# Building the next product's X inside gate's second pass, and scaling differences in layer norm

### What is the reference?

```python
x = x + 0.5 * ffn(layernorm(x), w12, b12, w3, b3)
x = x + attn(layernorm(x), Wq, Wk, Wv, Wo)
x = x + 0.5 * ffn(layernorm(x), w12, b12, w3, b3)

def layernorm(x, eps=1e-5):
    m = mean(x, -1); v = var(x, -1)
    return (x - m) / sqrt(v + eps)

def ffn(x, w12, b12, w3, b3):          # 4096 -> 2 x 4096 -> 4096
    x1, x2 = split(x @ w12.T + b12, 2, -1)
    return (silu(x1) * x2) @ w3.T + b3

def attn(x, Wq, Wk, Wv, Wo):           # 32 heads, 8 key heads, D = 128
    # softmax over the heads of one token, rotary factors on q and k
    return heads(x @ Wq, x @ Wk, x @ Wv) @ Wo
```

### What does the change do?

- After a gate product X is built in another way (`p.built`, for w3A and w3C). In gate's second pass the products silu * gate of block C11 go straight to xs0 (they are A), those of C12 to the first part of xs3 (they are B); neither is stored. The stored blocks D and C are loaded into xs3 and xs4 near the start of the second pass, and `next_x` makes T2 and T4 from them per column block. At the boundary only D is loaded again, into xs1, and T1 = D - T2, T3 = T2 - A.
- In layer norm D - B and C - A are taken from the raw blocks ahead of the statistics' use. A and B are centred and scaled, the two differences only scaled; D and C follow by sums.
- In every product but the first, the weight sums of unit 7 stand amid the X sums instead of behind them.

Counters of semaphores are left out of the diff.

```diff
--- before.py
+++ after.py
@@ -67,6 +67,8 @@
     nfin = 0
     loads = []
     for p in projs:
+
+        p.built = bool(projs.index(p)) and projs[projs.index(p) - 1].kind == "gate"
 
         p.stat = p.kind == "res" and p is not projs[-1]
         p.units, p.blocks, p.loads = [], [], []
@@ -184,8 +186,9 @@
                 b.last = u.g == 1 and u.j == p.J - 1
                 if p.kind == "gate":
                     b.y = nfin % 2
-                    yst[b.y] += 1
-                    b.yst = yst[b.y]
+                    b.ybefore = yst[b.y]
+                    if u.g == 1:
+                        yst[b.y] += 1
                     n["a1"] += 2
                     b.a1 = n["a1"]
                 elif p.kind == "res":
...
@@ -382,6 +412,10 @@
         def chunks(k):
 
             return block4(k).rearrange("p (k c n) -> p k c n", k=2, c=8)
+
+        def bchunk(j):
+
+            return xs[3][:, 512 * (j % 12):512 * (j % 12) + 512]
 
         def mov(u, name):
 
@@ -675,7 +709,7 @@
                         sy.dma_start(out=xn[p.name][1, 0], in_=block4(4)).then_inc(xst[1], 16)
                     else:
                         o = projs[q - 1]
-                        sy.wait_ge(mm, o.nmm)
+                        sy.wait_ge(mm, o.at[(2, o.J - 1)].mm1 if p.built else o.nmm)
                         if o.kind == "gate":
                             sy.wait_ge(yst[0], 16 * o.yst[0])
                             sy.wait_ge(yst[1], 16 * o.yst[1])
@@ -687,9 +721,17 @@
 
                                 for r in range(6):
                                     sy.wait_ge(rst[r], 16 * o.rld[r])
-                        for k, (kh, T) in ((0, (0, 0)), (1, (0, 1)), (3, (1, 1)), (4, (1, 0))):
-                            sy.dma_start(out=block4(k), in_=xn[p.name][kh, T]
-                                         ).then_inc(xl[k], 16)
+                        if p.built:
+
+                            sy.dma_start(out=block4(1), in_=xn[p.name][1, 1]
+                                         ).then_inc(xl[1], 16)
+
+                            sy.wait_ge(dF, projs[q - 1].nF)
+                        else:
+                            for k, (kh, T) in ((0, (0, 0)), (1, (0, 1)), (3, (1, 1)),
+                                               (4, (1, 0))):
+                                sy.dma_start(out=block4(k), in_=xn[p.name][kh, T]
+                                             ).then_inc(xl[k], 16)
                     nu = len(p.units)
                     for s in range(nu + 5):
                         u = p.units[s] if s < nu else None
@@ -764,12 +806,23 @@
                                     ).then_inc(zst[b.zb], 16)
                         elif p.kind == "gate":
                             for b in p.by.get(s - 3, []):
+                                if b.g == 2:
+                                    continue
                                 sy.wait_ge(dF, b.F)
                                 sy.dma_start(
                                     out=gatedst[p.name][b.h, b.T].rearrange(
                                         "p (k c n) -> p k c n", k=2, c=8)[:, b.j % 2, b.j // 2],
                                     in_=gbuf(b, 2)
                                 ).then_inc(yst[b.y], 16)
+                            if s == p.n1 + 2:
+
+                                sy.wait_ge(yst[0], 16 * p.yst[0])
+                                sy.wait_ge(yst[1], 16 * p.yst[1])
+                                sy.wait_ge(mm, p.at[(4, p.J - 1)].mm1)
+                                sy.dma_start(out=block4(3), in_=gatedst[p.name][1, 1]
+                                             ).then_inc(xl[3], 16)
+                                sy.dma_start(out=block4(4), in_=gatedst[p.name][1, 0]
+                                             ).then_inc(xl[4], 16)
                         else:
                             for b in p.by.get(s - 2, []):
                                 sy.wait_ge(dF, b.F)
@@ -866,10 +919,15 @@
                             if u.i == 1:
                                 if p.ln:
                                     t.wait_ge(dX, p.dxA)
+                                elif p.built:
+                                    o = projs[q - 1]
+                                    t.wait_ge(dF, o.by[o.at[(2, o.J - 1)].s][0].F)
                                 else:
                                     t.wait_ge(xl[0], 16 * p.xl[0])
                             elif u.i == 5:
                                 t.wait_ge(dX, p.dxT1)
+                            elif u.i == 4 and p.built:
+                                t.wait_ge(dG, 3 * projs[q - 1].ng)
                             elif u.i == 4:
                                 t.wait_ge(dX, p.dxT4)
                             elif u.i == 6:
@@ -1195,12 +1253,40 @@
                     v.wait_ge(dZ, u.Z)
                     v.tensor_add(z[:, :], zb[ZB6][:, :], z[:, :]).then_inc(dU, 1)
 
+            def next_x(v, p, j):
+
+                n = 3 * (p.ng - p.J + j)
+                if j == 0:
+                    v.wait_ge(xl[3], 16 * p.xln[0])
+                    v.wait_ge(xl[4], 16 * p.xln[1])
+                v.wait_ge(dF, p.by[p.at[(3, j)].s][0].F)
+                t2, t4 = (chunks(k)[:, j % 2, j // 2] for k in (3, 4))
+                v.tensor_sub(t2, t2, bchunk(j)).then_inc(dG, 1)
+                v.wait_ge(dG, n + 1)
+                v.tensor_add(t2, t2, chunks(0)[:, j % 2, j // 2]).then_inc(dG, 1)
+                v.wait_ge(dG, n + 2)
+                v.tensor_sub(t4, t4, t2).then_inc(dG, 1)
+
             def finals(v, p, b):
                 if p.kind == "gate":
                     v.wait_ge(af1, b.a1)
-                    if b.yst > 1:
-                        v.wait_ge(yst[b.y], 16 * (b.yst - 1))
-                    v.tensor_mul(gbuf(b, 2), gbuf(b, 0), gbuf(b, 1)).then_inc(dF, 1)
+                    if b.g == 1:
+                        if b.ybefore:
+                            v.wait_ge(yst[b.y], 16 * b.ybefore)
+                        v.tensor_mul(gbuf(b, 2), gbuf(b, 0), gbuf(b, 1)).then_inc(dF, 1)
+                    elif b.nm == "C11":
+
+                        v.wait_ge(mm, p.at[(1, p.J - 1)].mm1)
+                        v.tensor_mul(chunks(0)[:, b.j % 2, b.j // 2], gbuf(b, 0), gbuf(b, 1)
+                                     ).then_inc(dF, 1)
+                    else:
+                        v.wait_ge(mm, p.at[(6, p.J - 1)].mm1)
+                        v.tensor_mul(bchunk(b.j), gbuf(b, 0), gbuf(b, 1)).then_inc(dF, 1)
+                        if b.j >= 2:
+                            next_x(v, p, b.j - 2)
+                        if b.j == p.J - 1:
+                            next_x(v, p, b.j - 1)
+                            next_x(v, p, b.j)
                 elif p.kind == "res":
                     v.wait_ge(dU, b.U)
                     v.wait_ge(rld[b.r], 16 * b.rld)
@@ -1218,47 +1304,85 @@
                 v.tensor_sub(sub(k, 2), sub(k, 6), sub(k, 1)).then_inc(dX, 1)
 
             def build_x(v, p, q):
+                if p.built:
+                    o = projs[q - 1]
+                    v.wait_ge(xl[1], 16 * p.xl[1])
+                    v.wait_ge(dG, 3 * o.ng)
+
+                    v.tensor_sub(block4(1), block4(1), block4(3)).then_inc(dX, 1)
+                    sub_blocks(v, 1, p.dxT1r)
+
+                    v.wait_ge(mm, o.nmm)
+                    v.tensor_sub(block4(2), block4(3), block4(0)).then_inc(dX, 1)
+                    sub_blocks(v, 2, p.dxT3r)
+                    weights(v, p, p.at[(7, 0)])
+                    sub_blocks(v, 3, p.dxT3)
+                    return
                 if p.ln:
-                    d0 = p.dxstat - 4
+                    for k in (1, 3, 0, 4):
+                        v.wait_ge(xg[k], 16 * p.nxst)
+                    if q == 0:
+                        v.wait_ge(pst, 32)
+
+                    v.tensor_sub(block4(2), block4(3), block4(1)).then_inc(dX, 1)
+                    v.tensor_sub(block4(4), block4(4), block4(0)).then_inc(dX, 1)
                     v.wait_ge(aX, p.ax + 2)
                     v.wait_ge(pst, projs[q - 1].npst if q else 32)
                     for T in range(2):
                         v.tensor_mul(var[T], mu[:, 512 * T:512 * T + 512],
                                      mu[:, 512 * T:512 * T + 512]).then_inc(dX, 1)
                     for T in range(2):
-                        v.wait_ge(dX, d0 + T + 1)
+                        v.wait_ge(dX, p.dxdif + T + 1)
                         v.scalar_tensor_tensor(var[T], B_SQ[T][:, :], EPS, var[T], ALU.add,
                                                ALU.subtract).then_inc(dX, 1)
                     v.wait_ge(aX, p.ax + 6)
-                    n = p.dxstat
-                    for k, T in ((0, 0), (1, 1), (3, 1), (4, 0)):
-                        v.wait_ge(xg[k], 16 * p.nxst)
+                    m_ = [mu[:, 512 * T:512 * T + 512].rearrange("p (o n) -> p o n", o=1
```

(94 more changed lines are left out.)

### Where does the old version spend its time?

The page is one execution under the profiler, slowest core; times in us unless marked ns, Lnnn a source line. Parts: engine busy times, 40 slices in busy tenths (PEclk is TensorE's granted clock), DMA queues, the critical chain, the costliest instruction groups (busy, mean ns, idle before and its releaser), DMA issues.

```text
span 4075.3 us, 70695 instructions; the slowest of 8 cores (4029.4 to 4075.3 us)
## 1 busy us (share of the span) xinstructions
PE 3269.5 (80%) x25184; PEld 2389.2 (59%) x25184; DVE 2497.8 (61%) x2981; ACT 1419.5 (35%) x3171; POOL 206.9 (5%) x424
## 2 busy tenths in 40 slices
PE   4499998893997728999765499782899999958987
PEld 1366666772665616676664266561666667845766
DVE  2765566775565666666555556566555557756667
ACT  3133333551433412333323133341333334522333
POOL 0000000000000000000001000000000000000000
PEclk8799999996999969999885699996999999979999
DMA  8377777894888995777995588898355558975798
GB/s 136 93 151 154 159 148 184 207 210 143 188 179 230 229 212 122 159 165 182 212 216 165 150 189 181 227 242 192 88 118 126 117 120 226 219 200 135 173 238 259
DMA packets 215573, 717.76 MB, mean 176 GB/s; under 512 B 18880, under 2 KB 76224, under 8 KB 160192
## 3 DMA queue, kind: packets, MB, share of 16 engines
q0 software_dynamic: 51264, 381.80, 49.2%
q1 hardware_dynamic: 163968, 331.45, 24.4%
HBM read 816.04 MB, written 182.45 MB: 245 GB/s over the span
## 4 chain that ended last, share of the span: by engine, by line
PE 59%; DMA 20%; DVE 9%; issue 5%; ACT 4%; SPq 1%; another core or an unknown queue 0%; DVEq 0%; ACTq 0%; POOL 0%; POOLq 0%
PE bk L806 37%; PE bk L901 21%; DMA x<-xs 3%; DMA xs<-x 2%; ACT fin L1084 1%; DMA xs<-qd 1%; DMA zb<-u_w3A 1%; DMA xs<-xn_w3C 1%; DMA xs<-xin 1%; DMA zb<-p_qkv 1%; ACT fin L1082 1%; DMA zb<-u_qkv 1%; DMA out<-xs 1%; DVE raw L1159 1%; DMA xs<-xn_wo 1%
## 5 line engine op out<-in xcount | busy, mean ns | idle before, releaser
L901 PE MATMUL bk<-xs,raw 128*128 128x512 f16 x4352 | 975.4, 383 | 142.9 <-DVE xs L1245 67.6
L901 PEld LDWEIGHTS bk<-xs,raw 128*128 128x128 f16 x4352 | 428.8, 99 | 640.3 <-issue 163.8
L806 PE MATMUL bk<-xs,raw 128*128 128x256 f16 x4896 | 627.3, 280 | 147.9 <-DVE wla L1114 74.2
L806 PE MATMUL bk<-xs,wlb 128*128 128x256 f16 x5440 | 662.2, 274 | 47.3 <-ACT e1b L1047 47.2
L806 PE MATMUL bk<-xs,wla 128*128 128x256 f16 x5440 | 659.9, 274 | 48.4 <-ACT e1a L1047 48.2
L806 PE MATMUL bk<-xs,wsum 128*128 128x256 f16 x3264 | 419.4, 280 | 295.7 <-DVE xs L1218 156.9
L806 PEld LDWEIGHTS bk<-xs,raw 128*128 128x128 f16 x4896 | 488.6, 100 | 222.7 <-issue 154.9
L806 PEld LDWEIGHTS bk<-xs,wlb 128*128 128x128 f16 x5440 | 532.0, 99 | 136.8 <-issue 65.1
L806 PEld LDWEIGHTS bk<-xs,wla 128*128 128x128 f16 x5440 | 529.8, 98 | 138.1 <-issue 68.0
L806 PEld LDWEIGHTS bk<-xs,wsum 128*128 128x128 f16 x3264 | 326.5, 100 | 372.5 <-issue 300.0
L1139 DVE TENSOR_TENSOR wsum<-raw 128x4096 f16<-128x4096 f16 x44 | 100.8, 2291 | 236.5 <-PE bk L806 236.5
(11 more groups left out here) (127 smaller groups left out, 3510.3 us busy)
## 6 DMA issues: line engine op xcount, KB each, us to landing
raw<-w POOLq DMA_DIRECT2D x168, 1024.0 KB, 10.7
raw<-s_w12A POOLq DMA_DIRECT2D x48, 1024.0 KB, 7.3
raw<-wqkv POOLq DMA_DIRECT2D x48, 1024.0 KB, 11.4
raw<-wo POOLq DMA_DIRECT2D x32, 1024.0 KB, 11.4
raw<-s_w3A POOLq DMA_DIRECT2D x24, 1024.0 KB, 9.3
s_w12A<-raw SPq DMA_DIRECT2D x16, 1024.0 KB, 8.3
x<-fin SPq DMA_DIRECT2D x32, 512.0 KB, 6.4
x<-xs SPq DMA_DIRECT2D x32, 512.0 KB, 8.0
```

The lines of the kernel that those rows point to most:

```text
L806: r = t.matmul(ps, wt[:, woff + 128 * c:woff + 128 * c + 128], mv[:, c], start=(first and c == 0), stop=(c == 7), skip_group_check=not first)
L901: r = t.matmul(ps, W[:, o:o + 128], xb[:, kk, c], start=(kk == 0 and c == 0), stop=(kk == 1 and c == 7))
```

### What were the times without the change?

| | |
|---|---|
| time, median of 3 runs | 4067.82 us (4052.22 to 4075.66) |
| the profiled execution | 4077.33 us, slowest core's span 4075.3 us |
| spans of the 8 cores | 4029.4 to 4075.3 us |
| mean granted TensorE clock | 0.909 to 0.913 |
| busy on the slowest core | PE 3269.5 us (80%), VectorE 2497.8 (61%), ScalarE 1419.5 (35%) |
| chain that ended last | PE 59%, DMA 20%, VectorE 9%, issue 5%, ScalarE 4% |
| TensorE waits for X sums (L1218) | 156.9 us in 5 waits, longest 46.0 |
| TensorE waits for weight sums in wlb (L1114) | 157.7 us in 23 waits |
| TensorE waits for the scaled A (L1245) | 67.6 us in 3 waits |
| TensorE waits for A loaded, at w3A and at w3C | 29.9 and 23.7 us |
| one sum of whole X blocks, 128 x 8192 (L1253) | 4426 ns |
| centring or scaling half a block, 128 x 4096 (L1242, L1245) | 2287, 2284 ns |
| one sum of X sub-blocks, 128 x 2048 (L1213) | 1223 ns |
| sum of weight blocks, 128 x 4096 (L1125) | 2291 ns |
| one of a unit's four weight sums, 128 x 1024 (L1109) | 692 ns |
| 3610 to 3680 us: PE busy, granted clock | 16.60 us, 0.62 |
| 2870 to 3610 us: PE busy, granted clock | 707.46 us, 0.99 |

### What was expected?

The prediction took TensorE to wait at the head of a product for X to be loaded and built by VectorE, and summed over boundaries: 85 + 2 + 6 - 58 - 8 = 27 us faster, 4041 us, range 4005 to 4078.

### Did it help?

The edit cost 0.56% of the run time.

The changed kernel is slower: over the runs of both kernels on one chip its time is 1.0056 times that of the kernel before, 95% interval 1.0036 to 1.0075, with medians of 4095.96 us after and 4073.56 us before. The forecast was 27 us faster. The profiled execution has spans of 4060.2 to 4083.5 us on the eight cores (before 4029.4 to 4075.3), at a mean granted clock of 0.904 to 0.910 (before 0.909 to 0.913).

A forecast was written before the change was run, and what follows sets the result against it.

The forecast's parts named there:

- the early weight sums: At wo, the weight sums placed earlier were to give 2 us.
- The boundary from gate: Gate to w3C and w3A: removed store waits and three of four loads save 40 and perhaps 45 us, 85 together.
- stores left out: Gate's second pass: stores left out win back 6 us.
- The chain: Gate to w3C: one 4.4 us difference and four of 1.2 us give T1 near 3630, unit 7 near 3645.
- Layer norm: VectorE first needs all four raw blocks: 27 us lost there, 27 at qkv, 4 at the first product, 58 together.
- That sum: After layer norm, from the last block at 2827.6: difference 4.4, variance 4.5, then further steps, T1 near 2873 against 2851.1.
- the term for the early load of 4 MB: Gate's second pass: the early load stands ahead of small reloads, 8 us lost.
- The way to the other side: Gate's second pass: VectorE, nearly full, stalls TensorE 1.5 us per column block, 48 us over both gates, giving 4089 us.

### Why was the prediction wrong?

**Main cause of the outcome.** Two costs outweigh the gain: layer norm's new order, and the load of D and C in one piece. With layer norm's build of X put back as it was and all else kept, the kernel took 0.9849 times the time of the kernel before (interval 0.976 to 0.9937), where the whole change took 1.0056 times: layer norm's new order is the larger cost. The other is the load of D and C, 4 MB at once near the start of gate's second pass: put alone into the kernel before, it made it 1.0097 times as long (1.0053 to 1.0142) and stretched the four column blocks around it from 38.0 and 39.9 to 54.5 and 57.1 us. In the profiled executions, as means of the eight cores, the heads of the three products behind layer norm (up to unit 7 of their first column block) are 71.9 us longer than with its build put back (33.9 at qkv, 34.2 and 3.8 at the two gate products), and the stretches around the early load grew by 34.9 us: 106.8 in all, against 86.9 us gained at the boundaries from gate, in w12A's second pass and at wo, and about 5 us that the early weight sums save net at qkv and w12C.

**The boundary from gate was right at w3C and too high at w3A.** The forecast was 85 us saved at the two boundaries (40 at w3C, 45 at w3A) and 6 us by stores left out, 91 in all. The traces give 75.1 us at the boundaries, 39.2 at w3C and 35.9 at w3A, and 7.4 us in w12A's second pass, 82.5 in all. That the stores left out give the 7.4 us wasn't tested. The chain was the one described: at w3C unit 5 starts 23.8 us after TensorE's last matmul of gate (3648.8 to 3672.55) and unit 7 38.0 us after it, where 23.6 and 38.6 us had been forecast. At wo 4.4 us were gained by the early weight sums, where 2 were forecast.

**Layer norm was right in kind and somewhat small.** The forecast was that all four raw blocks must land before the first difference, and 58 us lost over three products: 27 us at each of qkv and w12C, counted to the start of unit 6, and 4 at the first product. The traces show 32.1 and 27.5 us, counted from the last C12 sum of the product before (VectorE's last step for a column block in the second pass), and 3.3 us at the first product's head, 62.9 in all. Counted on to the first C12 sum of each product it is 70.7. At w12C the last block landed at 2818 and T1 was ready at 2867.7, 49.7 us later; 45.4 us had been forecast. That sum has one difference of whole blocks ahead of the variance, but the code makes two there, and one is 4.4 us. Layer norm's order alone costs 34 us at each of the two heads, as the kernel with its build put back shows.

**The early weight sums hid a part of this.** With layer norm's build put back and the early weight sums kept, the stretches from unit 7 to the first C12 sum stay as long (423.4 us at qkv, 545.3 at w12C; in the kernel before 415.6 and 538.4). The early weight sums bring unit 7 forward (heads of 100.6 and 99.2 us, against 108.9 and 109.7) and give most of it back, 7.8 and 6.2 us, up to the first C12 sum, in part as a new wait for unit 6: 5.87 us at qkv and 4.01 us at w12C on the slowest core of the changed kernel.

**The step that failed was the term for the early load of 4 MB.** It was forecast as a load standing ahead of small reloads, and priced at 8 us over both gates, with no row behind the 8. It cost 34.9 us (15.2 and 19.7). The stretches came out 45.7 us worse than forecast; 26.9 of these are this term, 12.7 the products behind layer norm and 9.9 the boundaries from gate, and wo and the stores gave 3.8 back. A 256 KB reload of zb, which VectorE needs for the next column block, was issued 1.5 us behind these 4 MB (the burst) and took 27.9 us to land instead of 5.0. A column block takes 13.3 us in the steady second pass, so VectorE stood for 20.39 us and TensorE for 16.96. The price could have been worked out from the trace before: the four loads at the boundary to w3C, 8 MB, took 27 us from issue (3620.2) to the last landing (3647.2) with no weight load issued beside them. 4 MB would take half of that, and beside the weight loads they took 23.7 us, more than one column block's 13.3.

**Order on the queue.** In the trace the reload lands 5.7 us behind the burst that was queued ahead of it on the same queue (27.9 us from 3446.31, and 23.7 us from 3444.81). The Trainium skill, "DMA: Bandwidth & Descriptors", section "Queues, rings and completion order", says that each DMA engine takes the descriptors of one ring in order and changes between queues at the end of a packet. By that rule a reload from another queue should pass the burst but share its engines. The trace agrees in part. With the burst on ScalarE's queue, the first two reloads that SyncE issued behind its start took 14.7 to 20.5 us to land, against 23.4 to 28.7 us with both on SyncE's queue (cores 0, 3 and 7). The first of the two landed 4.9 to 8.7 us ahead of the burst's second load. The second, issued 10.6 to 13.2 us behind the start of the burst, landed 1.6 to 4.4 us behind it, so another queue didn't let it pass. Both were issued later within the burst than their like on one queue, which by itself shortens the time to landing.

**The way to the other side had another mechanism.** The forecast's strongest way to a slower kernel was VectorE being nearly full in the second pass, at 1.5 us per column block, 48 in all. The kernel did come out slower, but not by that. After the stall column blocks of w12C are 13.3 us apart again (3508.22 to 3521.52), as before the change, although next_x runs in each of them. With the 4 MB cut into eight pairs of pieces, and the same VectorE work, the four column blocks took 38.3 and 41.2 us, against 38.0 and 39.9 in the kernel before. VectorE's added work costs nothing measurable there.

**What stays open.** With the 4 MB issued by ScalarE one unit later the four column blocks took 41.6 and 45.9 us, against 53.2 and 59.6. That run changed both the queue and the moment of the critical reload, and doesn't tell the two apart. The boundary from gate and the early weight sums weren't taken out alone; what they give is read from stretches of the traces. With the pieces the head of w3A was 7 us longer than in the changed kernel (44.1 us against 37.1), as VectorE waits there for the last pair (6.29 us on core 3). A kernel with the old layer norm and the pieces together wasn't tried.

### What carries over to other kernels?

- A large load moved off a boundary isn't free because its own consumer is late: ask which small transfer follows it on the queue, and within what time that one is needed. Cut the large load into pieces that each land well within the period of the small ones, and ask when the last piece is needed.
- When sums replace scalings to save operations, look at what the first consumer needs first. Scaling each block as it lands kept VectorE and TensorE at work during 57 us of loads (2770.2 to 2827.6); needing all four blocks for the first step put that whole work behind the last landing.
- Where a change bundles several edits, price each stretch apart. Here 75 us were gained at the boundaries from gate, and the sum over the kernel was still a loss.

### What did the runs show of the hardware that was not expected?

- A 256 KB reload lands in 2.4 to 8.4 us in the rest of w12C's second pass (core 3 of the changed kernel), and in 25.0 to 30.2 us when it is the first issued behind 4 MB on the same queue (26.0 to 30.2 us on the eight cores of the changed kernel, 25.0 to 28.3 with the 4 MB alone added to the kernel before). Behind the first 0.5 MB of the load cut into pieces it took 8.3 to 15.9 us on the eight cores, with a wait of 7.4 us on VectorE on the slowest: pieces of 0.5 MB don't remove the effect on every core.
- A stall costs a little beyond itself. With the 4 MB alone added to the kernel before, TensorE's next 16 matmuls after the wait of 14.26 us took 3.57 us, where 16 of the same shape take 1.91 us in the steady pass. In the changed kernel the granted clock was 0.88 from 3415 to 3500 us, around the stall, and 1.00 in the stretches on both sides:

```profile
2907.00:3415.00 508.00, 499.12 (x3572) 348.38 (x3571) 279.96 (x376) 195.46 (x446) 24.80 (x47) 1.00 0.55 128
3415.00:3500.00 85.00, 61.92 (x521) 51.87 (x520) 52.77 (x76) 34.34 (x84) 4.74 (x9) 0.88 0.76 199
3500.00:3648.00 148.00, 139.54 (x1249) 120.31 (x1247) 126.11 (x197) 81.71 (x200) 11.61 (x22) 1.00 0.80 200
```

The columns are the stretch and its length, the busy time of TensorE, its weight loads, VectorE, ScalarE and GpSimd with the number of instructions, the granted clock, the DMA share and GB/s.
